# Sparse expert stage: rows sent to places of their two experts by indirect transfers, 23 tiles of 256 places in place of 32 dense expert steps

**Profile.** One profiled execution on the slowest core, in us unless ns is written; L12 is line 12 of the kernel. 1 busy time (PEld: TensorE's weight loads), 2 busy tenths in 40 slices (PEclk: granted clock), 3 DMA queues, 4 the chain that ended last, 5 costly groups with the idle time before them and its releaser, 6 DMA issues. The chain is left out here.

```text
span 2102.4 us, 81345 instructions
## 1 busy us (share of the span) xinstructions
PE 1812.8 (86%) x34824; PEld 1475.5 (70%) x34824; DVE 1509.8 (72%) x2902; ACT 1219.4 (58%) x2154; POOL 1192.1 (57%) x1018
## 2 busy tenths in 40 slices
PE   4999649999999999999962287799999889999999
PEld 3555339999999999999952155577777676666766
DVE  5777547788877777787844597799999666665654
ACT  3222317777777777777723466788888654343422
POOL 1222207888888878888821043677777564453543
PEclk8999869999999999999976598899999999999999
DMA  3000360000000000000011024211111130000000
GB/s 115 0 0 0 111 84 19 12 18 13 12 12 12 12 12 12 12 5 4 5 50 59 7 62 101 82 40 60 40 60 40 50 120 1 1 11 11 1 11 11
DMA packets 95649, 67.83 MB, mean 32 GB/s; under 512 B 64024, under 2 KB 84168, under 8 KB 95352
## 3 DMA queue, kind: packets, MB, share of 16 engines
q1 hardware_dynamic: 94420, 61.72, 10.8%
q10 hardware_dynamic: 932, 1.66, 0.6%
HBM read 47.95 MB, written 14.75 MB: 30 GB/s over the span
## 5 line engine op out<-in xcount | busy, mean ns | idle before, releaser
L1162 POOL TENSOR_TENSOR rel_probs<-rel_prob_full,rel_probs 128x512 f16<-128x512 f32 x512 | 626.4, 1253 | 182.3 <-ACT rel_prob_full L1147 142.7
L1201 DVE TENSOR_TENSOR rel_top<-rel_max_ps,rel_top 128x512 f16<-128x512 f32 x458 | 312.2, 682 | 151.9 <-PE rel_max_ps L1027 151.2
L1144 ACT ACTIVATE rel_probs<-rel_score_ps 128x512 f16<-128x512 f32 x448 | 267.8, 598 | 198.1 <-PE rel_score_ps L1027 192.8
L1945 POOL TENSOR_TENSOR heads_probs<-heads_prob_full,heads_probs 128x512 f16<-128x512 f32 (+3 forms) x256 | 248.6, 992 | 104.1 <-DVE heads_probs L1978 64.0
L1147 ACT ACTIVATE rel_prob_full<-rel_score_ps 128x512 f32<-128x512 f32 x512 | 304.0, 594 | 2.5 <-PE rel_score_ps L1027 1.3
L1027 PE MATMUL rel_score_ps<-rel_step_q_rel,RS 97*128 97x32 f16 x8192 | 287.1, 177 | 1.1 <-issue 0.6
L2370 POOL TENSOR_TENSOR causal_o<-causal_o 128x512 f16<-128x512 f32 x128 | 157.3, 1236 | 194.3 <-DVE causal_o L2486 194.3
L1027 PEld LDWEIGHTS rel_score_ps<-rel_step_q_rel,RS 97*128 97x128 f16 x8192 | 247.5, 96 | 1.9 <-issue 1.5
L1019 PE MATMUL rel_max_ps<-rel_step_q_key,KT 96*128 96x64 f16 x4192 | 211.1, 194 | 42.9 <-DVE rel_step_q_rel L1188 40.6
L1972 DVE TENSOR_TENSOR heads_biased<-heads_ps,heads_toeplitz 128x512 f32<-128x512 f32 (+3 forms) x384 | 197.6, 541 | 42.6 <-PE heads_ps L1864 41.3
L1027 PE MATMUL rel_max_ps<-rel_step_q_rel,RS 96*128 96x64 f16 x4192 | 211.8, 194 | 6.7 <-issue 6.7
(11 more groups left out here) (336 smaller groups left out, 3547.4 us busy)
## 6 DMA issues: line engine op xcount, KB each, us to landing
unit_queries<-causal_QT SPq DMA_DIRECT2D x16, 512.0 KB, 4.1
heads_toeplitz<-bias_tables SPq DMA_DIRECT2D x16, 512.0 KB, 4.1
heads_q<-unit_queries SPq DMA_DIRECT2D x32, 256.0 KB, 4.3
Q<-query_parts SPq DMA_DIRECT2D x96, 64.0 KB, 2.9
last_weight_stage<-in_L_ffn_W SPq DMA_DIRECT2D x4, 1024.0 KB, 5.4
causal_KT<-in_L_ffn_W SPq DMA_DIRECT2D x4, 1024.0 KB, 5.2
x_rows<-in_x SPq DMA_DIRECT2D x4, 512.0 KB, 5.8
query_parts<-proj_parts SPq DMA_DIRECT2D x2, 1024.0 KB, 5.1
```

The costliest lines, as they stand in the source:

```text
L1144: nc.scalar.activation(probs[:, HI, rt, :, q * LB:(q + 1) * LB], pz[:, rt % 2, :].rearrange("p (h l) -> p h l", l=LB), ACT.Exp)
L1162: nc.gpsimd.tensor_tensor(probs[:, LO, rt, :, q * LB:(q + 1) * LB], full[:, rt % 4, :].rearrange("p (h l) -> p h l", l=LB), probs[:, HI, r ...
L1201: nc.vector.tensor_tensor(top[:, u % 2, :], pm[:, rt % 2, :], top[:, u % 2, :], ALU.max).then_inc(raw_free, 1)
L1945: nc.gpsimd.tensor_tensor(probs[:, n_par(v), LO, at:at + w], full[:, m % 4, 0:w], probs[:, n_par(v), HI, at:at + w], ALU.subtract).then_in ...
```

**Timings so far.**

| what | value |
|---|---|
| time, median of 3 runs | 2100.23 us |
| the profiled execution: its time, and its span | 2104.14 us, 2102.4 us |
| TensorE busy over the span | 1812.8 us (86%) |
| TensorE busy in 1800 to 1900 us, granted clock | 99.75 us of 100, 1.00 |
| VectorE, ScalarE, GpSimd busy in 1800 to 1900 us | 64.29, 39.59, 46.93 us |
| TensorE, VectorE, ScalarE, GpSimd busy in 1480 to 1560 us (causal attention) | 73.90, 73.29, 68.97, 59.45 us of 80 |
| memory traffic over the span | read 47.95 MB, written 14.75 MB |

**Computes.**

```python
z = _layernorm(y, ln_g, ln_b)                       # 2048 rows of 256
logits = einsum('bth,he->bte', z, rW) + rb          # 8 experts
probs = softmax(logits, axis=-1)
topv, topi = top_k(probs, 2)                        # two experts a row
mask = sum(one_hot(topi, 8) * topv[..., None], axis=-2)
w = mask / maximum(sum(mask, axis=-1, keepdims=True), 1e-08)
hid = gelu(einsum('bth,ehf->btef', z, W1) + b1, approximate=False)   # 256 -> 512
outs = einsum('btef,efh->bteh', hid, W2) + b2                        # 512 -> 256
return x + sum(outs * w[..., None], axis=2)
```

**Change tried.** The rows of all four chunks are normalised and routed before any expert begins. Each row gets a place in the memory region of each of its two experts: TensorE counts the rows ahead of it with matmuls against ones and a triangle of ones. GpSimd sends each row, as float16 parts with its weights and its number, to the two places (32 indirect transfers of 128 rows). A table of 23 tiles of 256 places is computed on VectorE and read into registers by each engine; a tile has one expert. The places were filled earlier, during the relative attention, with blank rows whose number points past the real rows. For each tile SyncE fetches 256 rows, TensorE turns them, the expert's layers are applied with weights addressed by register, VectorE adds the bias and multiplies by the weight, and GpSimd adds the rows to a sum in memory with two indirect transfers that accumulate. They begin when those of the tile before have landed. At the end the sum is copied from memory to the output.

Both float16 parts of the hidden units are now made on VectorE. The weights are split in 17 jobs in place of 9, of the same total size.

```diff
+ROWS = 256
+NSLOT = E * T + (E - 1) * ROWS
+NTILE = 2 * T // ROWS + E - 1
+SW = H + E + 1
...
+                    if m >= QB:
+
+                        first, last = ((m - QB + i) * (NSLOT // ROWS) // (NB - QB) for i in range(2))
+                        for i in range(2):
+                            sp.dma_start(blocks[i, :, first:last, :],
+                                         k.blank_row[:, i, :].unsqueeze(1).broadcast_to([P, last - first, SW]))\
+                                .then_inc(filled, 16)
...
+                    sp.wait_ge(x_added, c + 1)
+                    sp.dma_start(sum_d[512 * c:512 * c + 512].rearrange("(t p) h -> p t h", p=P),
+                                 k.x[:, tiles(c), :]).then_inc(begun, 16)
+                sp.dma_start(sum_d[T:T + ROWS].rearrange("(t p) h -> p t h", p=P), k.x[:, 0:2, :]).then_inc(begun, 16)
+                sp.wait_ge(tab_ready, 1)
...
+                sp.wait_ge(scattered, 16 * 2 * TT)
+                for n in range(NTILE):
+                    if n >= RB:
+                        sp.wait_ge(added, 32 * (n - RB + 1))
+                    sp.dma_start(got[:, n % RB], slots_d[bass.ds(start[n], ROWS), :].rearrange("(j p) w -> p j w", p=P))\
+                        .then_inc(fetched[n % RB], 16)
+                sp.wait_ge(added, 32 * NTILE)
+                rows = out.rearrange("b t h -> (b t) h")
+                for c in range(TC):
+                    sp.dma_start(rows[512 * c:512 * c + 512, :], sum_d[512 * c:512 * c + 512, :]).then_inc(stored, 16)
...
+                def rank(c):
+
+                    pe.wait_ge(masked, c + 1)
...
+                        t = 4 * c + j
+                        for i in range(t):
+                            nc.tensor.matmul(ps[:, 0, j * E:(j + 1) * E], k.ones[:], m16[:, i, :], start=(i == 0), stop=False)
+                        last = nc.tensor.matmul(ps[:, 0, j * E:(j + 1) * E], before, m16[:, t, :], start=(t == 0), stop=True)
+                    if c + 1 == TC:
+                        for t in range(TT):
+                            last = nc.tensor.matmul(ps[:, 0, 8 * E:9 * E], k.ones[:], m16[:, t, :], start=(t == 0),
+                                                    stop=(t + 1 == TT))
+                    last.then_inc(ranked, 1)
...
+                def flip(n):
+                    pe.wait_ge(fetched[n % RB], 16 * (n // RB + 1))
+                    if n >= 2:
+                        pe.wait_ge(flip_copied, n - 1)
+                    else:
+                        pe.wait_ge(placed, TC)
+                    for x in range(2):
+                        for kc in range(KC):
+                            for i in range(2):
+                                m = ((x * KC + kc) * 2 + i) * P
+                                q = (x * KC + kc) * P
+                                last = nc.tensor.transpose(ps[:, n % 2, :].bitcast(F16)[:, m:m + P],
+                                                           got16[:, n % RB, i, q:q + P], k.ident16[:])
+                    last.then_inc(flipped, 1)
+
+                def hidden(n):
+                    if n == 0:
+                        pe.wait_ge(w_lo, NJ)
+                        pe.wait_ge(o_lo, 2 * TT)
+                    pe.wait_ge(flip_copied, n + 1)
+                    for g in range(2):
+                        if n >= 2:
+                            pe.wait_ge(full_ready, FC * (n - 2) + 2 * g + 2)
+                        for i in range(2):
+                            f = 2 * g + i
+                            m = 0
+                            for x, y in PRODUCTS:
+                                for kc in range(KC):
+                                    of = w1[:, x, kc].rearrange("p e f -> p (e f)")
+                                    last = nc.tensor.matmul(ph[:, 2 * (n % 2) + g, i * ROWS:(i + 1) * ROWS],
+                                                            of[:, bass.ds(expert[n] * F + f * P, P)],
+                                                            zP[:, n % 2, y, kc, :], start=(m == 0), stop=(m == 5))
+                                    m += 1
+                        last.then_inc(hid_ready, 1)
+
+                def down(n):
+                    pe.wait_ge(lo_ready, FC * (n + 1))
+                    if n >= 2:
+                        pe.wait_ge(with_b2, n - 1)
+                    else:
+                        pe.wait_ge(y_copied, TT)
+                    for j in range(2):
+                        m = 0
+                        for f in range(FC):
+                            for x, y in PRODUCTS:
+                                of = w2[:, y].rearrange("p m h -> p (m h)")
+                                last = nc.tensor.matmul(py[:, n % 2, j * H:(j + 1) * H],
+                                                        parts[:, n % 2, x, f, j * P:(j + 1) * P],
+                                                        of[:, bass.ds(expert[n] * (FC * H) + f * H, H)],
+                                                        start=(m == 0), stop=(m == 3 * FC - 1))
+                                m += 1
+                    last.then_inc(down_ready, 1)
...
+                for n in range(NTILE):
+                    if n + 1 < NTILE:
                         hidden(n + 1)
+                    if n + 2 < NTILE:
+                        flip(n + 2)
                     down(n)
...
+                def flip_copy(n):
+                    act.wait_ge(flipped, n + 1)
+                    if n >= 2:
+                        act.wait_ge(hid_ready, 2 * (n - 1))
+                    nc.scalar.copy(zS[:, n % 2, :], ps[:, n % 2, :].bitcast(F16)).then_inc(flip_copied, 1)
 
                 def gelu(n):
                     for f in range(FC):
-                        act.wait_ge(hid_ready, FC * n + f + 1)
+                        act.wait_ge(hid_ready, 2 * n + f // 2 + 1)
                         if n >= 2:
                             act.wait_ge(lo_ready, FC * (n - 2) + f + 1)
-                        m = n % E * FC + f
-                        nc.scalar.activation(full[:, n % 2, f, :], ph[:, f, :], ACT.Gelu,
-                                             bias=b1T[:, m:m + 1]).then_inc(full_ready, 1)
...
+                def sent_part(c):
+                    pool.wait_ge(sent_hi, c + 1)
+                    nc.gpsimd.tensor_tensor(sent16[c][:, :, H:2 * H], k.acc[:, tiles(c), :], sent16[c][:, :, 0:H],
+                                            ALU.subtract).then_inc(sent_lo, 1)
+
+                def scatter(c):
+                    pool.wait_ge(sent_lo, c + 1)
+                    pool.wait_ge(w_ready, c + 1)
+                    pool.wait_ge(placed, c + 1)
+                    for t in range(4 * c, 4 * c + 4):
+                        for i in range(2):
+                            nc.gpsimd.indirect_dma_start(
+                                slots_d, bass.IndirectOffsetOnAxis(ap=place[:, i, t:t + 1], axis=0), sent[c][:, t % 4, :], None)\
+                                .then_inc(scattered, 16)
...
+                pool.wait_ge(begun, 16 * (TC + 1))
+                for n in range(NTILE):
+                    if n:
+
+                        pool.wait_ge(added, 32 * n)
+                    for j in range(2):
+                        pool.wait_ge(scaled, 2 * n + j + 1)
+                        nc.gpsimd.indirect_dma_start(
+                            sum_d, bass.IndirectOffsetOnAxis(ap=gotu[:, n % RB, j, SW - 1:SW], axis=0), ysc[:, n % 2, j, :],
+                            None, compute_op=ALU.add).then_inc(added, 16)
...
                 def halves(n):
                     if n >= 2:
-                        dve.wait_ge(down_ready, 2 * (n - 1))
+                        dve.wait_ge(down_ready, n - 1)
                     for f in range(FC):
                         dve.wait_ge(full_ready, FC * n + f + 1)
                         nc.vector.tensor_copy(parts[:, n % 2, HI, f, :], full[:, n % 2, f, :]).then_inc(hi_ready, 1)
+                        dve.wait_ge(hi_ready, FC * n + f + 1)
+                        nc.vector.tensor_tensor(parts[:, n % 2, LO, f, :], full[:, n % 2, f, :], parts[:, n % 2, HI, f, :],
+                                                ALU.subtract).then_inc(lo_ready, 1)
...
+                    dve.wait_ge(down_ready, n + 1)
+                    if n >= 2:
+                        dve.wait_ge(added, 32 * (n - 1))
+                    if n == 0:
+                        dve.wait_ge(b2_loaded, 16)
+                    nc.vector.tensor_tensor(ysc[:, n % 2], py[:, n % 2, :].rearrange("p (j h) -> p j h", j=2),
+                                            b2b[:, bass.ds(expert[n] * H, H)].unsqueeze(1).broadcast_to([P, 2, H]),
+                                            ALU.add).then_inc(with_b2, 1)
+                    dve.wait_ge(with_b2, n + 1)
+                    for j in range(2):
+                        of = got[:, n % RB, j, H:H + E]
```

(148 more changed lines are left out.)

324 lines of the change are left out of this document (136 added, 188 removed).

**After the run.** The edit saved 4.4% of the run time.

The changed kernel took 2008.55 us, median of 4 runs (2007.73 to 2013.12), where the kernel before took 2098.97 us beside it: a ratio of 0.9557, interval 0.9538 to 0.9576. It is 90 us faster. In a second comparison, where the kernel before took 2110.25 us, the ratio was 0.9592 (0.9569 to 0.9614).

A forecast was written before the change was run, and what follows sets the result against it. The prediction took the adds in series, each pair waiting for the pair before, to bind the tiles: tiles start near 1812 us, plus 172 us of tiles and 20 us of tail, gives 2004, about 2005 us, range 1955 to 2065 us.

The forecast's parts named there:

- the adds in memory: Expert tiles: each pair of indirect adds waits until the pair before has landed; likely what binds the tiles.
- TensorE with its 5.8 us: Expert tiles: half a dense step, 5.2 us, plus eight turns at 0.6 us; 133 us for 23 tiles.
- 7.5 us for a round: Adds of one tile: two issues and a read-modify-write of 256 rows, estimated 6 to 9 us, centre 7.5.
- 172 us for the tiles: Expert tiles: time of all 23, at the centre of 7.5 us for each tile's adds.
- the tail of 20 us: End of the kernel: last add lands in 5 us, then 2 MB go from memory to memory in about 15 us.
- 4.3 us of VectorE work a tile: Expert tiles: VectorE makes both float16 parts in some 3.1 us and scales in 1.2 us; does not bind.
- 40 us for the norm and routing of the last chunk: Ahead of the tiles: formerly hidden work comes into the open; the first chunk took 47 us, with waits in it.
- 25 us for what follows: Ahead of the tiles, after norm and routing: ranking, table, registers, last scatters, fetch and turn.
- should cost little: Relative attention: 19 MB of blank rows written where the queues are nearly idle; no size in us given.
- The strongest way to the other side: Expert tiles: adds take 12 us a tile, slow and strictly in series; 2108 us in all; chance of slower 0.06.

**Why the prediction was right in its time, and where its steps were not.**

The forecast was 2005 us (1955 to 2065), 95 us faster; measured were 2008.55 us, 90 us faster. The time is right to 4 us, but not because each of its terms was: three missed, one of them on the side of the gain and two of the loss, and it is luck that they cancelled.

**The cause of the gain.** It is the smaller number of expert tiles. Dense experts cost 32 steps of 10.4 us on TensorE, which did nothing but those matmuls for 350 us. With each row sent to its two experts, 23 tiles of 256 places remain. From the first hidden matmul to the end the kernel before needs 354.7 us and the changed one 160.2 us, 194.5 us less. A kernel that works each of the 23 tiles twice, all else equal, takes 140.7 us more (2162.7 against 2022.0 us) and is 2.45% slower than the kernel before: at 6.1 us a tile the count of tiles is what is gained by, and at 46 tiles nothing is left.

**What sets a tile's time.** The forecast said that the adds in memory would, as a pair of them waits for the pair before, and not TensorE with its 5.8 us. That held, by less than was thought: it put 7.5 us for a round, and 5.98 us were measured (issue 1.55, gap 0.3, landing 3.8, gap 0.3 us). That is the first mis-sized term: from the first to the last issue of an add pass 133.3 us, where the forecast had 172 us for the tiles. Of the tail of 20 us, 13.2 us were needed (3.8 us from the last issue to the copy, 9.4 us for the copy in place of 15 us), and the 13.7 us from the first hidden matmul to the first add were not in the sum. From the first hidden matmul to the end that gives 160.2 us in place of 192 us, 32 us less. With a third of TensorE's expert matmuls left out the stage up to the output copy stayed at 151.0 us, against 150.8 us. With two sums, so that a pair doesn't wait for the pair just before, it fell to 142.4 us, and TensorE's 5.69 us a tile came next. With both edits it fell to 114.5 us, 4.4 us a tile, where VectorE is 88% busy, 3.9 us a tile; the forecast had put 4.3 us of VectorE work a tile.

**The work ahead of the tiles.** The forecast put 40 us for the norm and routing of the last chunk, from the first chunk's 47 us before, and 25 us for what follows, after a stage of 77 us as before: 142 us from the first turn to the tiles. Measured were 163.5 us: 78.8 us of turns and products, 65.4 us of norm, routing and ranking, of which the ranking is 3.2 us, and 19.3 us for scatters, fetch and turn. The 40 us were the mis-sized term: 62 us were needed. The step that failed is that only the last chunk was counted. When the last turn starts, at 1762.7 us, the first chunk alone has its places (1758.4 us); the other three get theirs one after the other, at 1785.6, 1808.9 and 1827.9 us. The clock adds little: at 0.50 in 1800 to 1850 us, the first eight turns took 1.03 us in place of 0.46 us and the first 48 hidden matmuls 6.98 us in place of 5.24 us.

**The blank rows.** The forecast said that 19 MB written during the relative attention "should cost little", as the queues are nearly idle there. That step failed. The score matmuls of that stage span 777 us after, against 757 us before, and the blank rows alone, put into the kernel before, cost 26 us (ratio 1.0122, 1.0091 to 1.0153). They come as 12 bursts of 1.6 MB, and such a burst keeps the transfer engines over 90% busy for 7 to 8 us. TensorE then shows gaps of up to 2.8 us in which it waits for nothing that the profile shows, and after some of them its granted clock falls to 0.50 for some 10 us. The same bytes in bursts of a third of the size left the clock at 1.00 from 400 to 1000 us and cost 11 us. Why the gaps arise, and what the 11 us are, stays open; the changed kernel was not run with shorter bursts. A mean share of 14% for the transfer engines over the stage says nothing on the moments in which all are taken. Of the 20 us of that stage, 13.7 us are left at the first turn of the last part: the stage starts 3.6 us later, 3.1 us come back before the causal attention, and the first turn starts 6.6 us sooner after its last score matmul.

**The sum.** Counted on the traces, -32 us in the tiles and their tail, +21.5 us ahead of them and +13.7 us upstream come to +3 us: that is why the whole was near. The strongest way to the other side, 12 us a tile for the adds, lay at twice what the adds take.

**What to carry to other kernels.**

Price a stage that goes from dense to sparse by tiles times the longest of its loops, and write the loops down with their periods: here 5.98 us (adds in series), 5.69 us (TensorE) and 4.4 us (VectorE) lay so near that speeding up either of the first two alone took 8 us or nothing off the tiles, and both together 38 us. The 4.4 us are VectorE's as far as waits and busy time tell. What must be known before the first tile can start, here the routing of every row, leaves the shadow it had in the dense kernel; count every chunk that is then still to do, not the last alone. Spare bandwidth isn't free for a large write: here 19 MB cost 26 us in bursts of 1.6 MB and 11 us in bursts of a third of that, so try it in short pieces.

**What the runs showed of the hardware.**

- An indirect transfer of 128 rows of 1 KB that adds in memory: 1.55 us on GpSimd to issue, 3.8 us from issue to landing when it is alone with its pair; with two pairs in flight 3.9 us, median, and up to 5.2 us in the chain. A plain indirect scatter of 128 rows of 1060 bytes: 0.96 us to issue, landing in 3.12 us.
- A transfer burst can slow TensorE without touching its data: gaps that no semaphore explains (issue), 28 us of them in the relative attention with 12 bursts against 8.5 us without, and the clock at 0.50 after some of them. How the bursts cause the gaps is not shown.
- A VectorE operation on 128 x 32 numbers took 5.32 us, where its shortest took 0.19 us:

```profile
1769.59 4.21 POOL L2469 TENSOR_TENSOR last_w<-causal_KT,last_w 128x1024 f16<-128x1024 f32 x2
...
1770.56 5.32 DVE L2601 TENSOR_TENSOR causal_V<-causal_V,last_col 128x32 f32<-128x32 f32 x1
...
1773.75 2.06 POOL L2473 TENSOR_TENSOR last_sent_rows<-acc_rows,last_sent_rows 128x1024 f16<-128x1024 f32 x1
```

  It ends when GpSimd's operations end (1775.9 and 1775.8 us, by start and length). The Trainium skill, "SBUF — State Buffer", section "SBUF: two separate sides", says that a VectorE operation with two inputs in SBUF and a GpSimd operation that reads SBUF lock each other out of a shared port pair for a whole instruction; by that rule, the trace agrees. Three executions of this operation took 5.32, 2.30 and 2.24 us in the 84.7 us before the tiles, 9.3 us more than three of the shortest.
